# Self-attention: keys and queries as pairs of fp16 halves, tasks one slot sooner, and one transfer per head into the key buffer

## The diff under test

`st` and `QK` hold fp16, an upper and a lower half of every number, in the bytes that the float32 numbers had. The scores are made of three products of halves in place of one of float32 operands. The upper halves of the rotated parts are copies by ScalarE of GpSimd's sums, which now go to the product buffers; GpSimd then subtracts to get the lower halves. The lower halves of the unrotated part are made by VectorE from PSUM. The tasks, the shared rotated key and the halving of weights come one slot sooner. The 12 transfers of a group become 4, one per head: a partition of `st` holds three parts of one feature, and they go to three neighbouring partitions of `QK`. The narrow products of task 3 get a buffer of their own in `junk`.

```diff
--- before.py
+++ after.py
@@ -61,7 +61,7 @@
 BLOCKS = PCOLS // P
-GDMA = 16 * GROUP * PARTS
+GDMA = 16 * GROUP
 RING = 6
@@ -185,9 +185,11 @@
 
-        st = sb("st", [P, 2, PARTS, HCOLS])
-
-        QK = sb("QK", [DK, 2, GROUP, HCOLS])
+        sel1, sel2 = [junk[:, i, P:T].rearrange("p (a k) -> p a k", a=2) for i in range(TT)]
+
+        st = sb("st", [P, 2, PARTS, 2, HCOLS], FP16)
+
+        QK = sb("QK", [DK, 2, GROUP, 2, HCOLS], FP16)
         nmax = sb("nmax", [P, 2, 6])
@@ -207,8 +209,8 @@
                  "PT": PT[:, :, :, :].rearrange("p a b c -> p (a b c)").bitcast(F32),
-                 "st0": st[:, 0, :, :].rearrange("p a b -> p (a b)"),
-                 "st1": st[:, 1, :, :].rearrange("p a b -> p (a b)")}
+                 "st0": st[:, 0, :, :, :].rearrange("p a b c -> p (a b c)").bitcast(F32),
+                 "st1": st[:, 1, :, :, :].rearrange("p a b c -> p (a b c)").bitcast(F32)}
         to_halve = []
@@ -224,7 +226,7 @@
         WEIGHTS_NEEDED = {"krope": 1, (0, 0): 2, (0, 1): 3, (0, 2): 4, (0, 3): 5, "value2": 6, "value0": 7, "value4": 8, "proj": 10}
-        HALVED_IN = {6: (0, 2), 8: (2, 4), 9: (4, 5), 10: (5, 7), 11: (7, 8), 12: (8, 10)}
+        HALVED_IN = {5: (0, 2), 7: (2, 4), 8: (4, 5), 9: (5, 7), 10: (7, 8), 11: (8, 10)}
 
@@ -262,8 +264,11 @@
         s_mul = signal("rope_products", 1 + GROUPS * 3)
-        s_rot = signal("rope_done", 1 + GROUPS * 3, first=1)
-        s_copy = signal("nope_copied", GROUPS * 3)
+        s_rot = signal("rope_summed", 1 + GROUPS * 3)
+        s_ru = signal("rope_upper", 1 + GROUPS * 3)
+        s_rl = signal("rope_lower", 1 + GROUPS * 3, first=1)
+        s_copy = signal("nope_upper", GROUPS * 3)
+        s_nl = signal("nope_lower", GROUPS * 2)
 
@@ -284,11 +289,11 @@
 
-        TASK = [(g, n) for g in (2, 3, 0, 1) for n in range(4)]
-        NEXT_ROW_TASKS = 8
+        NEXT_ROW_TASKS = 7
+        TASK = [((h - NEXT_ROW_TASKS) % HEADS // 4, (h - NEXT_ROW_TASKS) % 4) for h in range(HEADS)]
         PE_STEPS = {
             1: [(-1, "heads2")], 2: [(1, "xnT")], 3: [(1, "lat")], 4: [(1, "srow")],
-            5: [(-1, "heads3")], 6: [(-1, "proj"), (1, "nT")], 7: [(1, "krope"), (1, "rank")],
+            5: [(-1, "heads3")], 6: [(-1, "proj"), (1, "nT"), (1, "krope")], 7: [(1, "rank")],
             8: [(1, "gate")], 9: [(0, "heads0"), (1, "selT")], 11: [(1, "value2")], 12: [(1, "value0")],
@@ -347,7 +352,7 @@
                 if n in (1, 3):
-                    s_copy.wait_ge(eng, r, 3 * g + {1: 1, 3: 3}[n])
+                    s_nl.wait_ge(eng, r, 2 * g + {1: 1, 3: 2}[n])
 
@@ -391,6 +396,39 @@
             return cols.rearrange("p (u k) -> p u k", u=TT)
+
+        def rope_steps(h, prev, cur, nxt):
+
+            n = (h - 1) % HEADS
+            for off, step in [(1 if n >= NEXT_ROW_TASKS else 0, TASK[n])] + PE_STEPS.get(n, []):
+                if h == 0:
+                    off -= 1
+                if (step == "krope" or isinstance(step, tuple) and step[1] != 1) and {-1: prev, 0: cur, 1: nxt}[off]:
+                    yield off, step
+
+        def rope_halves(step, half):
+
+            if step == "krope":
+                return st[:, 0, 1:3, half, KC0:KC0 + 4 * P].rearrange("p n (u a k) -> p n u a k", u=TT, a=2)[:, :, :, BASE, :]
+            g, n = step
+            if n == 0:
+                return st[:, g % 2, 1:3, half, KC0:KC0 + 4 * P].rearrange("p n (u a k) -> p n u a k", u=TT, a=2)[:, :, :, WIN, :]
+            at, width = {2: (QC, T), 3: (SC0, KEEP)}[n]
+            return st[:, g % 2, 1:3, half, at:at + width]
+
+        def rope_products(r, step):
+
+            if isinstance(step, tuple) and step[1] == 3:
+                return sel1[:, :, :], sel2[:, :, :]
+            n = r * (1 + 2 * GROUPS) + (0 if step == "krope" else 1 + 2 * step[0] + step[1] // 2)
+            return rot1[:, n % 2, :, :], rot2[:, n % 2, :, :]
+
+        def rope_sums(r, step):
+
+            buf = rope_products(r, step)[0]
+            if step == "krope" or step[1] == 0:
+                return buf.rearrange("p n (u k) -> p n u k", u=TT)
+            return buf
 
@@ -433,13 +471,12 @@
                 s_s.wait_ge(sp, r, GROUP * (g - 1), 1 if g < 2 else 0)
-                s_rot.wait_ge(sp, r, 1 + 3 * (g + 1))
-                s_copy.wait_ge(sp, r, 3 * (g + 1))
+                s_rl.wait_ge(sp, r, 1 + 3 * (g + 1))
+                s_nl.wait_ge(sp, r, 2 * (g + 1))
                 for j in range(GROUP):
-                    for part in range(PARTS):
-                        sp.dma_start(QK[PART * part:PART * (part + 1), g % 2, j, :],
-                                     st[PART * j:PART * (j + 1), g % 2, part, :])\
-                            .then_inc(s_group[g % 2].sem, 16)
+                    sp.dma_start(QK[:, g % 2, j, :, :].rearrange("p n c -> p (n c)"),
+                                 st[PART * j:PART * (j + 1), g % 2, :, :, :].rearrange("p a n c -> p (a n c)"))\
+                        .then_inc(s_group[g % 2].sem, 16)
 
@@ -579,9 +616,10 @@
                     s_low.wait_ge(pe, r, 2)
-                    product(halves[:, 0, :], cut(w_kn, ALL, slice(g * P, (g + 1) * P)), cut(nT2[par], ALL, ALL))
+                    nope = bank.rearrange("p (u a k) -> p u a k", u=TT, a=2)
+                    product(nope[:, :, BASE, :], cut(w_kn, ALL, slice(g * P, (g + 1) * P)), cut(nT2[par], ALL, ALL))
                     for c in range(CT):
-                        m = product(halves[:, 1, :], cut(w_win, ALL, c, col(0)), cut(xnT2[par], ALL, c, ALL),
+                        m = product(nope[:, :, WIN, :], cut(w_win, ALL, c, col(0)), cut(xnT2[par], ALL, c, ALL),
                                     start=(c == 0), stop=(c == CT - 1))
@@ -644,17 +682,22 @@
                 S = head_scores(h)
-                qk = QK[:, g % 2, j, :]
-                q0, q1 = qk[:, QC:QC + P], qk[:, QC + P:QC + T]
+                upper, lower = QK[:, g % 2, j, 0, :], QK[:, g % 2, j, 1, :]
+                q0, q1 = slice(QC, QC + P), slice(QC + P, QC + T)
 
...
 
-                add(S[:, 0:4 * P], q1, qk[:, KC0:KC0 + 4 * P], start=True)
+                def three(out, q, k, start=False):
+                    add(out, upper[:, q], upper[:, k], start=start)
+                    add(out, upper[:, q], lower[:, k])
+                    add(out, lower[:, q], upper[:, k])
+
+                three(S[:, 0:4 * P], q1, slice(KC0, KC0 + 4 * P), start=True)
                 add(S[:, 2 * P:4 * P], identb[:, :], maskb[:, :], stop=True)
 
-                add(S[:, 4 * P:4 * P + KEEP], q1, qk[:, SC0:SC0 + KEEP], start=True)
-                add(S[:, 4 * P + KEEP:7 * P], q0, qk[:, SC0:SC0 + KEEP + 2 * P])
+                three(S[:, 4 * P:4 * P + KEEP], q1, slice(SC0, SC0 + KEEP), start=True)
+                three(S[:, 4 * P + KEEP:7 * P], q0, slice(SC0, SC0 + KEEP + 2 * P))
                 add(S[:, 5 * P:7 * P], identb[:, :], maskb[:, :], stop=True)\
@@ -738,20 +781,31 @@
                     s_group[gg].wait_ge(act, r, GDMA * (g // 2))
-                    act.activation(keys(st[:, gg, 0, :], BASE), by_tile(halves[:, 0, :]), ACT.Copy, scale=1.0 / WSCALE)
-                    copy(keys(st[:, gg, 0, :], WIN), by_tile(halves[:, 1, :]), s_copy, scale=1.0 / WSCALE)
+                    copy(st[:, gg, 0, 0, KC0:KC0 + 4 * P], bank, s_copy, scale=1.0 / WSCALE)
                 if n == 3:
...
                     s_mul.wait_ge(act, r, nth_product((g, n)) + 1)
-                    copy(st[:, gg, 0, QC:QC + T], halves[:, 0, :], s_copy, scale=DK ** -0.5 / WSCALE)
-                    copy(st[:, gg, 0, SC0:SC0 + KEEP], bank[:, T:T + KEEP], s_copy, scale=1.0 / WSCALE)
+                    copy(st[:, gg, 0, 0, QC:QC + T], halves[:, 0, :], s_copy, scale=DK ** -0.5 / WSCALE)
+                    copy(st[:, gg, 0, 0, SC0:SC0 + KEEP], bank[:, T:T + KEEP], s_copy, scale=1.0 / WSCALE)
 
...
 
-                s_rot.wait_ge(act, r, 1)
+                s_rl.wait_ge(act, r, 1)
                 s_group[1].wait_ge(act, r, 0)
                 for part in (1, 2):
-                    act.activation(keys(st[:, 1, part, :], BASE), keys(st[:, 0, part, :], BASE), ACT.Copy)
+                    to, of = [st[:, n, part, :, KC0:KC0 + 4 * P].rearrange("p n (u a k) -> p n u a k", u=TT, a=2)[:, :, :, BASE, :]
+                              for n in (1, 0)]
+                    act.activation(to, of, ACT.Copy)
+
+            def rope_upper(r, step):
+
+                k = nth_product(step)
+                s_rot.wait_ge(act, r, k + 1)
+                if step == "krope":
+                    s_group[0].wait_ge(act, r, 0)
+                elif step[1] == 0:
+                    s_group[step[0] % 2].wait_ge(act, r, GDMA * (step[0] // 2))
+                copy(rope_halves(step, 0), rope_sums(r, step), s_ru)
 
@@ -837,6 +891,8 @@
                         uppers(c - 1, HEADS - 1)
+                    for off, step in rope_steps(h, prev, cur, nxt):
+                        rope_upper(c + off, step)
```

(67 more changed lines are left out.)

## The program it belongs to

```python
nq = _rms(x @ w_cq, g_qnorm);  ckv = _rms(x @ w_ckv, g_kvnorm)       # x is layer-normed, B = 16, T = 256
q  = concat([nq @ w_dq_nope, _rope(nq @ w_dq_rope)])                  # 16 heads x (32 + 64)
k1 = concat([ckv @ w_dk_nope, _rope(x @ w_krope / 16) for every head])
ks = concat([sel @ w_selk[:32], _rope(sel @ w_selk[32:])])            # sel: the 64 tokens with the highest x @ w_imp
kw = concat([x @ w_wink[:32], _rope(x @ w_wink[32:])])
a1 = _attn(q, k1, v1, causal=True);  a2 = _attn(q, ks, vs, causal=False);  a3 = _attn(q, kw, vw, causal=True)
out = (g[0] * a1 + g[1] * a2 + g[2] * a3) @ w_proj                    # float32 throughout
```

## Where the time went without the edit

| | before |
|---|---|
| time, median of 3 runs | 1831.51 us (1828.99 to 1833.27) |
| the profiled execution, its own time | 1833.58 us |
| its span | 1831.8 us |
| TensorE busy | 1572.9 us (86%) |
| VectorE busy | 1390.8 us (76%) |
| ScalarE busy | 1280.0 us (70%) |
| GpSimd busy | 930.2 us (51%) |
| 16 DMA engines, share of the span | 76.0% in the kernel's own queue |
| mean granted TensorE clock | 0.928 of full speed |

### Its profile

How to read it: one execution, slowest core, us unless ns; L and a number is a source line. 1 busy time by engine, 2 the same in 40 slices (tenths; PEclk the granted TensorE clock), 3 DMA queues, 4 the chain that set the end, 5 groups by cost and what they waited for, 6 DMA issues and landing times. The chain is left out here.

```text
span 1831.8 us, 46561 instructions
## 1 busy us (share of the span) xinstructions
PE 1572.9 (86%) x17582; PEld 1201.8 (66%) x17582; DVE 1390.8 (76%) x3295; ACT 1280.0 (70%) x3076; POOL 930.2 (51%) x679
## 2 busy tenths in 40 slices
PE   3899999999999999999999999847989977975049
PEld 2567677676776776776767777635878766864048
DVE  4778788787788887887887877635989754588876
ACT  2677878778778778787787787734878854586443
POOL 1456666566566666665665666534666630032410
PEclk7899999999999999999999999976989988998569
DMA  5488999899989899889899899855676853355524
GB/s 181 98 186 178 186 187 182 192 187 180 191 178 189 189 180 197 181 182 193 186 182 195 172 189 191 181 142 132 143 152 156 161 117 110 125 187 201 196 86 127
DMA packets 641391, 309.88 MB, mean 169 GB/s; under 512 B 580496, under 2 KB 593808, under 8 KB 640784
## 3 DMA queue, kind: packets, MB, share of 16 engines
q1 hardware_dynamic: 641168, 306.90, 76.0%
HBM read 50.69 MB, written 33.55 MB: 46 GB/s over the span
## 5 line engine op out<-in xcount | busy, mean ns | idle before, releaser
L895 POOL TENSOR_TENSOR PH<-Pr,PH 128x896 f16<-128x896 f32 x256 | 483.6, 1889 | 118.8 <-ACT PH L718 118.8
L821 ACT ACTIVATE Pr<-ps,nmax 128x256 f32<-128x256 f32 (+2 forms) x1536 | 453.1, 404 | 110.6 <-DVE nmax L1088 110.0
L651 PE MATMUL ps<-QK 96*128 96x512 f32 (+2 forms) x1536 | 496.4, 440 | 5.2 <-ACT Pr L821 3.8
L876 POOL TENSOR_TENSOR st<-rot 128x512 f32<-128x512 f32 (+1 forms) x208 | 211.8, 1018 | 360.3 <-DVE rot L1005 360.3
L651 PEld LDWEIGHTS ps<-QK 96*128 96x128 f32 x1536 | 213.2, 192 | 99.3 <-issue 86.4
L718 ACT ACTIVATE PH<-Pr 128x896 f16<-128x896 f32 x256 | 243.3, 950 | 38.3 <-DMA PT<-PH 25.0
L1084 DVE TENSOR_REDUCE nmax<-ps 128x2 f32<-128x512 f32 x256 | 175.0, 684 | 57.1 <-PE ps L651 57.1
L679 PE MATMUL ps<-V_upper,PT 128*128 128x33 f16 x2048 | 168.7, 178 | 19.3 <-DMA PT<-PH 19.2
L679 PEld LDWEIGHTS ps<-V_upper,PT 128*128 128x128 f16 x2048 | 162.1, 97 | 29.6 <-issue 24.9
L682 PE MATMUL ps<-V_upper,PT 128*128 128x33 f16 x2048 | 168.5, 178 | 0.0
L680 PE MATMUL ps<-V_lower,PT 128*128 128x32 f16 x2048 | 168.4, 177 | 0.0
(11 more groups left out here) (310 smaller groups left out, 4588.3 us busy)
## 6 DMA issues: line engine op xcount, KB each, us to landing
QK<-st SPq DMA_DIRECT2D x768, 104.0 KB, 2.2
u_scratch<-ubuf SPq DMA_DIRECT2D x16, 768.0 KB, 3.8
ubuf<-u_scratch SPq DMA_DIRECT2D x16, 768.0 KB, 5.7
PT<-PH SPq DMA_TRANSPOSE x288, 4.2
xin<-in_x SPq DMA_DIRECT2D x16, 256.0 KB, 3.5
x_residual<-in_x SPq DMA_DIRECT2D x16, 256.0 KB, 3.4
x_scratch<-x_residual SPq DMA_DIRECT2D x16, 256.0 KB, 2.7
x<-x_scratch SPq DMA_DIRECT2D x16, 256.0 KB, 3.0
```

Source lines behind the costliest of these rows:

```text
L651: return pe.matmul(out, left, right, start=start, stop=stop, skip_group_check=True)
L821: m = act.activation(out, src, ACT.Exp, bias=nmax[:, h % 2, c:c + 1])
L876: pool.tensor_tensor(out, first, second, ALU.add).then_inc(s_rot.sem, 1)
L895: pool.tensor_tensor(both[:, 1, :], Pr[:, h % 2, :], both[:, 0, :], ALU.subtract)\
```

## Timing with the edit

Change in run time: +0.82%.

The changed kernel takes 1848.12 us (median of 4, 1842.3 to 1854.2), the kernel before 1830.25 us beside it. The ratio is 1.0082 with a 95% interval of 1.006 to 1.0104: slower by 0.8%, where 4% faster was forecast. The profiled execution took 1842.3 us, with a span of 1840.5 us. It was the fastest of the four, so the two traces are only 9 of the 18 us apart.

What follows compares the result with a forecast made beforehand. TensorE was taken as the self-attention's limit, DMA close behind and limiting after the change. Rows of 76 us would become 71, 5 us less for 16 rows, 80 us in all, giving 1752 us, between 1712 and 1800.

Steps and rivals of the forecast that it cites:

- TensorE's part of the scores becomes shorter by 0.6 us a head, 9 us a row: Self-attention scores: one head falls from 1.95 us to about 1.35 with masks, plus a little for loads.
- 64 us a row: Self-attention: TensorE would need 64 us of a 76 us row after the change.
- this time would come off the row until DMA or another engine is full: Self-attention row: with five resources between 60 and 70 us, the row falls 5 us, to 71 us.
- the work added to VectorE and ScalarE hides under the row: Self-attention row: ScalarE gains about 6 us (59 to 65), VectorE 5 (61 to 66), within a 71 us row.
- the DMA engines would be the next limit at their share of 0.92: Self-attention row: DMA engines still want 0.92 of 76, about 70 us a row, and become the limit.
- only the number of transfers falls, and nothing comes of it: Transfers into the key buffer: bytes stay, only their number falls, DMA still wants about 70 us a row.
- The rival: Rotation through GpSimd, ScalarE, GpSimd: waits hold up transfers and maxima 3 us a row, 1865 us; any slower outcome given 0.06.
- The length of a row: Self-attention: 16 rows of the batch at 76 us each, with three rows taken as 228 us.

Runs made afterwards that it cites:

- both light engines: Changed kernel with VectorE's lower halves of the unrotated part and ScalarE's upper halves of the rotated parts made for few columns only: 1816.69 us, ratio 0.9909.

## Looking back

### Why the prediction was wrong

The forecast was 1752 us, and 1848.1 us were measured; before it was 1830.3 us.

**That TensorE's part of the scores becomes shorter by 0.6 us a head, 9 us a row: right in kind, too large.** One head's scores took 1.95 us before and 1.37 us after, but over all heads the medians are 1.85 and 1.37, 7.7 us a row. TensorE's whole busy time fell by 5.2 us a row, from 69.8 to 64.6; about 1.6 us of the difference is the lower clock described below. That 64 us a row had been forecast for TensorE is luck: the start, 73 us, was too high and the saving, 9 us, too large.

**That this time would come off the row until DMA or another engine is full: wrong, and the main cause of the outcome.** TensorE was busy 219.88 of 228 us before, and that was read as the only limit with all others free to follow. After the change its busy time was 5.2 us a row shorter, its idle time 5.8 us longer (2.1 to 7.9), and the row took 72.5 us in place of 71.9. Of the 16 us more that TensorE was idle in 228 us, 6.3 were waits for the bank of the shared key, 3.6 for the lower half of the selected tokens, 3.2 for transposes and 2.3 for a bank that VectorE held for its new lower halves. When one more of the three products was left out, the kernel went from 1848.1 to only 1835.0 us: TensorE's busy time fell by another 3.0 us a row, and its idle time rose by 2.9. So once TensorE is a little shorter, it no longer sets the row alone. The waits follow the order of work across three engines: scores on TensorE, maxima on VectorE, exponentials and upper halves on ScalarE, then the transposes, with tasks and banks between them, each engine in program order. That VectorE at 87% and ScalarE at 86% of the stretch are full enough to hand their waits on is a reading of the traces; no run shows it by itself.

**That the work added to VectorE and ScalarE hides under the row: wrong.** With VectorE's new lower halves cut to a few columns the kernel took 1824.8 us, 23 less, for 42 us of its busy time; with ScalarE's new copies cut 1840.5 us, 8 less for 60 us; with both 1816.7 us, 31 less. About 16 of VectorE's 23 us lie in the slot of the shared key. The sum of busy times had these terms at about the right size (5 and 6 us a row; 4.8 and 5.7 measured) and gave them no price, because each engine's total stayed below the row.

**The schedule, which the prediction left out.** The shared key moved into slot 6 beside the projection and the latents, and took a bank that VectorE frees only after its new lower halves. TensorE stood 2.1 us there in each row, and in six of 14 rows it then dropped to 1.2 GHz. The next scores came 9.5 to 9.7 us after the last, 10.8 to 11.3 us where the clock fell, and 6.3 us in the kernel before. With the latents a slot sooner and the projection a slot later the wait was gone and the kernel took 1825.1 us, 23 less and 0.3% faster than before. So taking the wait of this slot away is enough to turn the loss into a small gain. The width of VectorE's lower halves is only a small part of the wait: with them cut to a few columns it was still 1.7 us, as they stand behind the maxima in VectorE's order. With the slot relieved and both light engines together the kernel took 1805.7 us, 42 us less than the change.

**The clock, also left out.** Between 130 and 1150 us TensorE ran at 1.2 GHz for no time before and for 44.4 us after. At 1.2 GHz half of that is lost, so at most 22 us; the six falls in the slot of the shared key cost 1.7 us each, 10 us that are part of its 23. The Trainium skill, TensorE: Matmul & The Clock Gate, section "HAM oscillation — how this bites in real kernels", says that idle gaps between bursts of matmuls bring the clock down and the next burst starts slow. The trace agrees in part: the clock fell in six of the 14 rows with the same 2.1 us wait, and there the burst behind the wait started at full clock. In the row shown, matmuls of 256 columns took 0.27 us for the first microsecond behind the 2.12 us wait and 0.42 us after that.

**That the DMA engines would be the next limit at their share of 0.92: wrong.** One transfer per head put into the kernel before raised the share from 0.92 to 1.02 and left the time at 1830.3 us, and the fastest variant of the changed kernel, 1805.7 us, ran with a share of 1.06. The Trainium skill, Perfetto Trace Analysis, section "Identifying the Most-Contended Engine", warns that the occupancy of the 16 DMA engines misleads; this pair of runs shows it here.

**That only the number of transfers falls, and nothing comes of it: wrong in the other direction.** In the changed kernel twelve transfers per group took 1868.8 us, 21 more. Issuing them held the queue 8.7 us in place of 4.1, the transposes behind them came later, and TensorE's wait for them in 228 us was 13.9 us in place of 5.0. Without the merging the halves would have been 2.2% slower than the kernel before.

**The rival, that the rotation's way through GpSimd, ScalarE and GpSimd holds up the row by 3 us, for 1865 us: its GpSimd work is not the cause.** With GpSimd's subtractions cut, 28 us less work in 228, the kernel took 1851.6 us. The hand-overs between the engines stayed in that run and are not tested. The price of the rival was also summed wrongly: 3 us in 16 rows are 48 us, which gives 1880 us from the kernel before or 1800 from the forecast, and not 1865.

**The length of a row.** The prediction took 228 us for three rows and got 76 us; the trace has 71.9 us between equal points of successive rows, and the 228 us hold 51 heads, 3.2 rows. Every load of a row was therefore counted 6% too high. As the row and the loads grew alike, this is not what turned the forecast wrong.

Open: with the crowded slot and most of the work added to VectorE and ScalarE gone, 1805.7 us remain against 1752 forecast. In that kernel TensorE is still idle 18 of 228 us: 5.8 in waits for transposes, 4.2 for the normalised input, 3.6 for the selected tokens, the rest in shorter ones. What removing them would bring, which would need the order of the slots changed for all engines, was not tried.

### What to carry to other kernels

When the fullest engine at 96% is made shorter, do not take the row less the saving as the new row. Here TensorE's busy time fell by 5.2 us a row and the row did not get shorter, with VectorE and ScalarE at 87% and 86%. Give work added to them a price even while they are not full: here half of VectorE's and an eighth of ScalarE's came back as time. Follow each step that a reordering moves to the bank it takes and to the instruction that frees that bank, and allow for matmuls behind a new wait at half clock. Test whether an engine is still the limit by leaving more of its work out, and read from the trace how much of it the clock took back: here 96 us of matmuls left out took 49 us from TensorE's busy time and 13 us from the kernel.

### What the runs showed of the hardware that was not expected

- The DMA share went from 0.92 to 1.02 with as many packets of 3328 B, at 184 to 186 GB/s and with no change of the time. In the trace's packet records those of 3328 B took 235 ns on average before and 262 ns with one transfer per head, and all the others, most of them of 256 B, 23.0 and 25.4 ns.
- Less work on TensorE went with a lower clock: between 130 and 1150 us there was no time at 1.2 GHz before, 44 us with three products of halves, and 137 us with two in place of three, which took back part of what was saved.
- Issuing transfers costs the queue's time by their number: 12 of 104 KB held it 8.7 us, 4 of 312 KB 4.1 us.
